# Flamingo block with routed splines on one core: residual rows in four slots, two buffers for normalised rows and context halves, another GpSimd order, three batches kept back from the scatter

## What was changed

x1 is written over x, in one array of four slots, and a slot is loaded anew once its four output rows are stored. `XH`, `CTXH` and `CTXL` get two buffers, so the normalised rows wait for the gather two batches back. GpSimd's order in a step becomes: statistics, two normalised rows, coefficient, y0, centred context, slices, candidates, and at the end the context halves, now of the next batch. The last three batches are not stored in the main loop: their y0 rows stay in SBUF, VectorE copies the spline values into them by the one-hot (`merge`), and SyncE stores the full rows; GpSimd scatters the other 52 row groups. The tail's spline work is cut into ten units, single groups first, and four chunks of placing instead of three.

```diff
@@ -61,6 +62,9 @@
+    def row_slot(self, lag):
+        return self.batch(lag) % 4
...
@@ -164,9 +168,8 @@
-        X = sb("X", [P, 3, R, D], F32)
-        X1 = sb("X1", [P, 3, R, D], F32)
-        XH = sb("XH", [P, R, D], F32)
+        X = sb("X", [P, 4, R, D], F32)
+        XH = sb("XH", [P, 2, R, D], F32)
...
@@ -179,8 +182,8 @@
-        CTXH = sb("CTXH", [P, D], F32R)
-        CTXL = sb("CTXL", [P, D], F32R)
+        CTXH = sb("CTXH", [P, 2, D], F32R)
+        CTXL = sb("CTXL", [P, 2, D], F32R)
...
@@ -290,25 +293,30 @@
+        MASKF = XH[:, 0, 0, 0:KEYS]
+        ONES = XH[:, 0, 0, KEYS:KEYS + P]
-        U = X[:, 0, 0, :]
-        U2 = X[:, 0, 1, :]
-        VFRAC = X[:, 0, 2, :]
-        FIN = X[:, 0, 3, :].rearrange("p (t j) -> p t j", j=DS)
-        BIT = [X[:, 1, 0, 256 * n:256 * (n + 1)].bitcast(U8) for n in range(4)]
-        SEL = [X[:, 1 + n, 1 - n:3 - n, :].rearrange("p i d -> p (i d)").rearrange("p (a c) -> p a c", c=DS)
+        U = XH[:, 1, 0, :]
+        U2 = XH[:, 1, 1, :]
+        VFRAC = XH[:, 1, 2, :]
+        FIN = XH[:, 1, 3, :].rearrange("p (t j) -> p t j", j=DS)
+        BIT = [CC[:, 256 * n:256 * (n + 1)].bitcast(U8) for n in range(4)]
+        SEL = [XH[:, 0, 2 * n:2 * n + 2, :].rearrange("p i d -> p (i d)").rearrange("p (a c) -> p a c", c=DS)
-        FT = [X[:, 2, 2, 128 * n:128 * (n + 1)] for n in range(2)]
-        FT2 = [X[:, 2, 2, 256 + 128 * n:256 + 128 * (n + 1)] for n in range(2)]
-        RANGE = X[:, 2, 3, 0:2 * TT].rearrange("p (t w) -> p t w", w=2)
-        PLACES = [range(0, 8), range(8, 24), range(24, TT)]
+        FT = [CTX[:, 0, 128 * n:128 * (n + 1)] for n in range(2)]
+        FT2 = [CTX[:, 0, 256 + 128 * n:256 + 128 * (n + 1)] for n in range(2)]
+        RANGE = CTX[:, 1, 0:2 * TT].rearrange("p (t w) -> p t w", w=2)
+        PLACES = [range(0, 4), range(4, 12), range(12, 28), range(28, TT)]
+        UNITS = [[0], [1], [2], [3, 4], [5, 6], [7, 8], [9, 10], [11, 12], [13], [14, 15]]
+        UNIT_OF = {g: (u, m) for u, unit in enumerate(UNITS) for m, g in enumerate(unit)}
+        KEPT = 3
...
@@ -437,11 +446,7 @@
-            return X[:, (NB - 1) % 3] if last_at(st, lag) else XH
-        def needs_gathered(st):
-            return st.after(2, 1) and not last_at(st, 2)
+            return XH[:, st.batch(lag) % 2]
...
@@ -472,20 +478,27 @@
+            load_rows(xv, 3)
             def step(st, source):
+                if st.on(-2) and st.after(-2, 3):
+                    sp.wait_ge(ctx_low, st.batch(-2) - 2)
+                    load_context(st.batch(-2))
                 if st.on(2):
-                    slot = st.slot(2)
-                    for i in range(R):
-                        sp.wait_ge(y0_ready, R * st.batch(2) + i + 1)
-                        sp.dma_start(outv[st.batch(2), :, i, :], X1[:, slot, i, :]).then_inc(y_out[slot], 16)
-                if st.on(1) and st.on(-2):
-                    sp.wait_ge(x1_half, 2 * R * (st.batch(1) + 1))
-                    load(source, st.slot(1), st.batch(-2))
+                    b, slot = st.batch(2), st.row_slot(2)
+                    for i in range(R if b < NB - KEPT else 0):
+                        sp.wait_ge(y0_ready, R * b + i + 1)
+                        sp.dma_start(outv[b, :, i, :], X[:, slot, i, :]).then_inc(y_out[slot], 16)
+                if st.on(-2) and st.after(-2, 4):
+                    b, slot = st.batch(-2), st.row_slot(-2)
+                    sp.wait_ge(y_out[slot], 16 * R * (b // 4))
+                    load_rows(source, b)
                 sp.wait_ge(flag_ready, 1).then_inc(g_out, 16)
+                for n in range(4):
+                    sp.wait_ge(x_in[n], 16)
                 with sp.Fori(0, NB) as b:
...
@@ -504,8 +516,12 @@
                 steps(sp, lambda st: step(st, xv))
-            for n in range(3):
-                sp.wait_ge(y_out[n], 16 * R * len(range(n, NB, 3)))
+            for n, b in enumerate(range(NB - KEPT, NB)):
+                for i in range(R):
+                    sp.wait_ge(merged, R * n + i + 1)
+                    sp.dma_start(outv[b, :, i, :], X[:, b % 4, i, :]).then_inc(y_out[b % 4], 16)
+            for n in range(4):
+                sp.wait_ge(y_out[n], 16 * R * len(range(n, NB, 4)))
...
@@ -539,20 +555,22 @@
                     nc.gpsimd.tensor_tensor(R1[:, :], GVE, HALFNEG[:, 0:R], ALU.pow).then_inc(g_rstd, 1)
-                pool.wait_ge(g_again, 48)
+                pool.wait_ge(g_again, 64)
                 pool.wait_ge(no_readout, 1)
             def split_context(st):
-                if st.on(1):
-                    context = CTX[:, st.slot(1), :]
-                    if st.after(1, 1):
-                        wait_apart(pool, o_full, 2 * R * st.batch(1), p_apart)
-                    nc.gpsimd.tensor_scalar(CTXH[:, :], context, 1.0, 0.0, ALU.mult, ALU.add).then_inc(ctx_high, 1)
-                    wait_apart(pool, ctx_high, st.batch(1) + 1, p_apart)
-                    nc.gpsimd.tensor_tensor(CTXL[:, :], context, CTXH[:, :].bitcast(F32),
+                if st.on(0):
+                    b = st.batch(0)
+                    context, high = CTX[:, st.slot(0), :], CTXH[:, b % 2, :]
+                    wait_apart(pool, ctx_mean, b + 1, p_apart)
+                    if b >= 2:
+                        wait_apart(pool, o_full, 2 * R * (b - 1), p_apart)
+                    nc.gpsimd.tensor_scalar(high, context, 1.0, 0.0, ALU.mult, ALU.add).then_inc(ctx_high, 1)
+                    wait_apart(pool, ctx_high, b + 1, p_apart)
+                    nc.gpsimd.tensor_tensor(CTXL[:, b % 2, :], context, high.bitcast(F32),
                                             ALU.subtract).then_inc(ctx_low, 1)
...
@@ -588,11 +606,11 @@
                 if st.on(2):
-                    if needs_gathered(st):
-                        wait_apart(pool, gathered, st.batch(2), p_apart)
+                    if st.after(2, 2):
+                        wait_apart(pool, gathered, st.batch(2) - 1, p_apart)
                     wait_apart(pool, factors, st.batch(2) + 1, p_apart)
                     for i in range(R - 2):
-                        nc.gpsimd.tensor_scalar(normed_rows(st, 2)[:, i, :], X1[:, st.slot(2), i, :],
+                        nc.gpsimd.tensor_scalar(normed_rows(st, 2)[:, i, :], X[:, st.row_slot(2), i, :],
                                                 RR[:, 1, i:i + 1], NMR[:, i:i + 1], ALU.mult,
...
@@ -653,7 +671,8 @@
                             wait_apart(pool, normed_last, st.batch(2) + 1, p_apart)
-                        nc.gpsimd.tensor_scalar(X1[:, k, i, :], X1[:, k, i, :], YA[:, i:i + 1],
+                        rows = X[:, st.row_slot(2), i, :]
+                        nc.gpsimd.tensor_scalar(rows, rows, YA[:, i:i + 1],
                                                 YC[:, i:i + 1], ALU.mult, ALU.add).then_inc(y0_ready, 1)
...
@@ -669,28 +688,28 @@
                 x1_statistics(st)
-                split_context(st)
+                first_rows(st)
                 coefficient(st)
-                first_rows(st)
+                first_output(st)
                 centre_context(st)
                 candidates(st)
-                first_output(st)
+                split_context(st)
                 x_rstd(st)
             pool.wait_ge(idx_ready, 1)
-            for n in range(3):
-                pool.wait_ge(y_out[n], 16 * R * len(range(n, NB, 3)))
-            for t in range(TT):
-                pool.wait_ge(fin_ready, t // 8 + 1)
+            for n in range(4):
+                pool.wait_ge(y_out[n], 16 * R * len(range(n, NB - KEPT, 4)))
+            for t in range(TT - R * KEPT):
+                pool.wait_ge(fin_ready, UNIT_OF[t // 4][0] + 1)
                 nc.gpsimd.indirect_dma_start(
                     FIN[:, t, :], None).then_inc(scattered, 16)
-            pool.wait_ge(scattered, 16 * TT)
+            pool.wait_ge(scattered, 16 * (TT - R * KEPT))
...
@@ -848,13 +867,16 @@
             for g in range(GROUPS):
-                n, half = g // 2 % 2, g % 2
+                half = g % 2
+                u, m = UNIT_OF[g]
+                if g == 0:
+                    act.wait_ge(gathered, NB - 1)
                 act.wait_ge(group_full, g + 1)
                 rows = PS[:, 4 * half:4 * half + 4, :].rearrange("p b (j c) -> p (b j) c", c=2 * GRID)
-                if g >= 4:
-                    act.wait_ge(fin_ready, g // 2 - 1)
-                nc.scalar.activation(SEL[n][:, 64 * half:64 * half + 64, :], rows[:, :, 0:GRID],
+                if u >= 2:
+                    act.wait_ge(fin_ready, u - 1)
+                nc.scalar.activation(SEL[u % 2][:, 64 * m:64 * m + 64, :], rows[:, :, 0:GRID],
                                      ACT.Copy).then_inc(lows_sb, 1)
...
@@ -1291,10 +1314,7 @@
-                    i, h, k = n // 2, n % 2, st.slot(1)
-                    if n == 0 and st.after(1, 3):
-                        dve.wait_ge(y_out[k], 16 * R * st.round(1))
+                    i, h, k = n // 2, n % 2, st.row_slot(1)
...
```

(122 more changed lines are left out.)

9 lines of the change are left out of this document (3 added, 6 removed).

## The program it belongs to

```python
def _forward(x, ...):                      # x: (16, 512, 1024)
    xn = (x - mu) * rsqrt(var + LN_EPS) * ln_gamma + ln_beta
    input_sigs = sign(xf)
    best_cluster = argmax(input_sigs @ cluster_sigs.T)
    tile_idx = argmax(where(in_cluster, input_sigs @ tile_sigs.T, -inf))
    x_slice = take_along_axis(xf, DIMS[tile_idx])             # 16 columns a row
    mn, mx = minimum and maximum of x_slice over ALL rows with the same tile
    u = clip((x_slice - mn) / (mx - mn + 1e-08), 0.0, 1.0 - 1e-06)
    gi = clip((u * GRID).astype(int32), 0, GRID - 1)
    delta = (bases[tile, j, gi] + slopes[tile, j, gi] * (u * GRID - gi)) * output_scale[tile]
    return x + zeros.at[rows, tok_dims].set(delta)

x = x + tanh(g_xattn) * softmax(layernorm(x) @ ctx.T / 32, masked) @ ctx
x = x + tanh(g_ffn) * forward(layernorm(x), ...)
```

## Where the time went without the edit

| quantity | value |
|---|---|
| time, median of 3 runs (range) | 645.73 us (641.25 to 648.3) |
| the profiled execution's own time | 640.55 us |
| its span | 638.8 us |
| mean granted TensorE clock | 0.865 |
| busy: PE, DVE, ACT, POOL | 471.0, 453.0, 357.2, 455.9 us |
| POOL busy / PE busy in the stretch 232 to 264 us (of 32 us) | 27.64 / 28.75 us |
| centred context (L606), once a step | 16 times, first at 10.3 us, last at 418.0 us |

### Its profile

The page is one execution under the profiler, slowest core; times in us unless marked ns, Lnnn a source line. Parts: engine busy times, 40 slices in busy tenths (PEclk is TensorE's granted clock), DMA queues, the critical chain, the costliest instruction groups (busy, mean ns, idle before and its releaser), DMA issues.

```text
span 638.8 us, 10971 instructions
## 1 busy us (share of the span) xinstructions
PE 471.0 (74%) x3574; PEld 379.0 (59%) x3576; DVE 453.0 (71%) x1036; ACT 357.2 (56%) x675; POOL 455.9 (71%) x629
## 2 busy tenths in 40 slices
PE   2998998797989789797979797988736525367000
PEld 1987787787869677686868686868524412122000
DVE  4248586888979797786778787959684658999300
ACT  2557576696959678595858596857537411123000
POOL 2316576889897988979686879887888570577774
PEclk9999698999989999997989899979859656688555
DMA  8604343452707164351516170720303020000000
GB/s 299 212 1 166 132 166 133 166 181 117 286 16 294 66 232 152 146 230 69 224 74 223 75 297 13 287 114 20 132 1 132 25 108 0 4 6 7 6 7 4
DMA packets 19771, 76.98 MB, mean 121 GB/s; under 512 B 6256, under 2 KB 7424, under 8 KB 17664
## 3 DMA queue, kind: packets, MB, share of 16 engines
q1 hardware_dynamic: 17376, 75.73, 30.7%
q0 software_dynamic: 2048, 0.53, 0.4%
q10 hardware_dynamic: 288, 0.00, 0.0%
HBM read 42.17 MB, written 34.08 MB: 119 GB/s over the span
## 4 chain that ended last, share of the span: by engine, by line
PE 62%; POOL 15%; issue 14%; DVE 4%; ACT 2%; DMA 1%; ACTq 0%; POOLq 0%; DVEq 0%
PE PS L945 19%; POOL out_dram L690 10%; PE PS L958 10%; PE PS L924 9%; PE PS L1008 6%; PE PS L1010 5%; PE PS L1009 4%; PE PS L987 2%; PE PS L976 2%; PE PS L974 1%; PE PS L996 1%; DMA G<-in_g_ffn_dram 1%; PE PS L942 1%; ACT JUNK L791 1%; ACT SG L727 1%
## 5 line engine op out<-in xcount | busy, mean ns | idle before, releaser
L727 ACT ACTIVATE SG<-PS,GB 128x512 f16<-128x512 f32 x128 | 99.0, 778 | 108.9 <-PE PS L958 107.7
L1305 DVE SCALAR_TENSOR_TENSOR X<-PS,COEF,X 128x512 f32<-128x512 f32 x128 | 94.5, 741 | 79.7 <-PE PS L1010 78.4
L945 PE MATMUL PS<-CT,XT 128*128 128x128 f32 x1024 | 135.1, 278 | 0.0
L945 PEld LDWEIGHTS PS<-CT,XT 128*128 128x128 f32 x1024 | 124.0, 192 | 3.8 <-issue 3.8
L958 PE MATMUL PS<-IDENT,XH 128*128 128x128 f32 x480 | 81.8, 299 | 22.0 <-issue 22.0
L690 POOL DMA_INDIRECT out_dram<-X,IDX x64 | 64.4, 1006 | 40.6 <-DVE X L1515 21.4
L958 PEld LDWEIGHTS PS<-IDENT,XH 128*128 128x128 f32 x480 | 63.9, 153 | 44.2 <-issue 31.6
L1008 PE MATMUL PS<-CTXH,PTH 128*128 128x512 f32 x128 | 66.8, 522 | 31.3 <-issue 30.0
L1334 DVE COPY_PREDICATED XH<-KBITS,XH 128x1024 f32<-128x1024 int32 (+3 forms) x180 | 84.4, 542 | 3.3 <-DVE XH L1334 0.3
L1352 DVE BATCH_NORM_STATS2 ST<-X 128x6 f32<-128x512 f32 x128 | 81.5, 680 | 4.0 <-DMA X<-in_x_dram 4.0
L656 POOL TENSOR_SCALAR X<-X,YA,YC 128x1024 f32<-128x1024 f32 x64 | 79.4, 1259 | 4.8 <-POOL YC L647 4.8
(11 more groups left out here) (173 smaller groups left out, 901.8 us busy)
## 6 DMA issues: line engine op xcount, KB each, us to landing
X<-in_x_dram SPq DMA_DIRECT2D x16, 2048.0 KB, 9.9
out_dram<-X SPq DMA_DIRECT2D x64, 512.0 KB, 2.9
CTX<-in_ctx_dram SPq DMA_DIRECT2D x16, 512.0 KB, 4.3
out_dram<-X,IDX POOLq DMA_INDIRECT x64, 2.1
SLOPE<-L_ffn_spline_slopes_dram SPq DMA_DIRECT2D x1, 64.0 KB, 4.7
XN<-_L_ffn_spline_bases_dram SPq DMA_DIRECT2D x1, 64.0 KB, 2.3
XN<-L_ffn_spline_slopes_dram SPq DMA_DIRECT2D x1, 64.0 KB, 2.2
G<-in_g_xattn_dram ACTq DMA_DIRECT2D x1, 0.5 KB, 3.0
```

The costliest lines, as they stand in the source:

```text
L727: nc.scalar.activation(out, source, function, **more).then_inc(bank_free, 1)
L945: mm = nc.tensor.matmul(keys[:, i, :], XT[:, c % 4, i * P:(i + 1) * P], CT[:, c, :], start=False, stop=(c == NC - 1 and i == R - 1))
L1305: nc.vector.scalar_tensor_tensor(X1[:, k, i, cols], OB[n % 2], COEF[:, i:i + 1], X[:, k, i, cols], ALU.mult, ALU.add, accum_out=OSUM[:, i, ...
```

## Expected

The prediction took GpSimd's scatters to bound the tail and the recurrence through x1 the main loop, with GpSimd having little to spare. It summed 645.7 - 20 (tail) - 12 (loop) = 613 us, range 600 to 626 us.

## On the chip

The edit saved 5.3% of the run time.

The changed kernel takes 611.46 us (median of 4 runs, 610.31 to 612.43) where the kernel before takes 646.82 us (median of 4, 641.25 to 648.3): a ratio of 0.9468 with a 95% interval of 0.9406 to 0.953. The profiled execution took 610.56 us, its span is 608.7 us (before: 640.55 and 638.8 us), and the mean granted clock is 0.896 (before 0.865). In two later sets of runs the kernel before had medians of 641.19 and 641.48 us, and against these the gain is 30 us and not 35 us.

What follows compares the result with a forecast made beforehand.

Steps and rivals of the forecast that it cites:

- 20 us from the tail: Tail: fewer scatters by GpSimd and earlier first spline values would together make the tail about 20 us shorter.
- 12 us from the loop: Main loop: 1 us less in each step would give about 12 us over the steady steps.
- The path through x1: Main loop: x1 whole, statistics, context halves (about 3.9 us with waits), normalised rows, transposes and readouts, next x1 whole.
- both of TensorE's waits go: Main loop: TensorE's 1.6 us waits before the first readout and before the first transpose should both go.
- About 2 us a step to spare on GpSimd: Main loop: GpSimd, busy 27.6 of 32 us, has only about 2 us to spare in a 27.2 us step.
- 1 us a step out of 3: Main loop: counted gain of 1 us a step, not 3, as GpSimd has little to spare and centred context gets later.
- The prediction's 27.2 us for a step: Main loop before the change: a step lasts (418.0 - 10.3) / 15 = 27.2 us.
- About 12 us over the steady steps: Main loop: the total gain forecast from 1 us less a step, about 12 us.
- 52 scatters, 68 us: Tail: GpSimd's 52 remaining scatters would take 68 us, 15.7 us less than 64 scatters, ending at 610 us.
- its case for the other side: GpSimd's chain bounds the loop, 16 steps each 1.5 us longer, merges double, no tail gain: 650 us; slower by over 1%, 0.02.
- the first unit: Tail: half as large with smaller placing, so the first spline values should come about 5 us earlier.
- The range and the chances: Whole kernel: 600 to 626 us; faster by over 1% 0.94, within 1% 0.04, slower by over 1% 0.02.

## Review

### Why the prediction was right in its sum and wrong in both terms

The time, 611.5 us, lies in the range given, and the forecast was 613 us (645.7 - 20 - 12 is 613.7). But the two terms of the sum, 20 us from the tail and 12 us from the loop, measured 12.5 and 17.6 us in the two traces.

**The main cause.** The time falls because GpSimd no longer makes the high and low halves of the context (1.05 and 2.6 us) between the statistics of x1 and the normalised rows, which TensorE waits for, but at the end of its step and for the next batch. With only their place in the order put back, the changed kernel takes 645.2 instead of 611.5 us, 33.7 us more; with the y0 pass in its old place the same move is worth 40.3 us (640.15 against 599.88 us). The price is paid in two ways, in TensorE's waits and in a lower granted clock behind them. Over the twelve full steps of the loop (from the fourth centring of a context to the sixteenth, when the pipeline is filled) the halves ahead cost the changed kernel 29.0 us, 21.6 us of it as TensorE's busy time for the same matmuls (clock 0.90 instead of 0.97) and 7.3 us as its idle time; with the y0 pass in its old place they cost 37.3 us, 14.9 us of it busy and 22.4 us idle time. The second cause is the tail, with 52 instead of 64 scatters and a smaller first unit: put back to the old tail, the kernel takes 626.35 us, so it is worth 14.9 us. Against these stand two losses. The y0 pass directly behind the first rows costs 11.6 us (with it behind the candidates the kernel takes 599.9 us), and the new slots and buffers, with GpSimd's old order, make the loop 13.1 us longer than the kernel before has it. Along this path the spans of the traces change by +13.1 us (slots and buffers, loop), -12.5 us (new tail), -42.7 us (halves to the end) and +12.0 us (y0 pass forward), together -30.1 us, which is the difference of the two spans.

**The path through x1: right. That both of TensorE's waits go: only one did.** The prediction said that the loop turns on x1 whole, statistics, halves, rows, transposes and readouts, and that TensorE's waits of 1.6 us ahead of the first readout and of 1.6 us ahead of the first transpose would go. The first went. The second shrank to about 0.7 us a step (6.3 + 2.3 us from 40 to 400 us). In their place came one of 2.2 us for the centred context, of which the prediction said only that it gets later. So TensorE's idle time in the twelve full steps fell by 3.3 us only, from 39.3 to 36.0 us. In the page's chain of the work that ended last TensorE's share fell from 62% to 13% of the span, and GpSimd's rose from 15% to 45%.

**About 2 us a step to spare on GpSimd, so 1 us a step out of 3: the step that failed in the loop.** That GpSimd's work bounds the changed loop was right: with 1.2 us of it left out in each step the kernel came down by 11.9 us, and a step with a granted clock of 1.00 from end to end (a full-clock step) from 27.8 to 27.2 us. But GpSimd had less to spare. In a full-clock step of the kernel before it is idle for 3.8 us, and the only wait for another engine in it is one of 0.8 us; the rest are short gaps between its own operations, and 3.26 us of idle time are left in the changed step, which has no such wait. So a full-clock step got only 0.1 us shorter, 27.8 instead of 27.9 us. The prediction's 27.2 us for a step was itself a mean with two short steps of the filling pipeline in it; full steps took 27.9 us at full clock and 29.3 us on average.

**"About 12 us over the steady steps": met by luck.** The twelve full steps gave 12.2 us, 1.0 us each, as forecast, but 8.9 us of it is TensorE's busy time at a higher mean clock (0.97 instead of 0.95), which was in no step of the working. The filling and the drain, of which the prediction had nothing, gave another 5.3 us.

**The y0 pass moved forward: a loss that the prediction did not price.** In the two steps before the running extremes begin, TensorE's wait for the centred context and the clock make 28.5 and 27.2 us of what takes 24.7 us each with y0 behind the candidates, 6.2 us in all. Ten further steps, with GpSimd as the bound in either order, differ by 3.4 us, and the filling and the drain by 2.8 us. GpSimd is busy for 24.7 us a step in these ten steps with either order. The pass's place does change how long operations of VectorE last: the maximum over the extremes has a median of 2.60 us in the changed kernel, where it mostly runs beside the low half of the context, 1.23 us where y0 stands behind, and 0.69 us with the halves ahead. The page GPSIMD Engine Reference of the Trainium skill, section Key points, says that GpSimd shares its SBUF interfaces with VectorE and contends with instructions that have two SBUF inputs or run in a two-port mode; this operation has two inputs in SBUF, and the trace agrees.

**The price of TensorE's idle time: missing.** The prediction counted a wait at its length. With the halves ahead, TensorE waited 3.4 us in one piece in each full step, the granted clock fell from 1.00 to 0.50 behind the wait for some 6 us, and over the twelve full steps the same matmuls took 325.3 us of busy time at a clock of 0.90; with the halves last it was 303.7 us at 0.97. In the kernel with both orders put back, a step with 3.5 us of TensorE's idle time took 31.00 us at a clock of 0.89 and one with the same idle time 27.96 us at 1.00. What makes the clock fall in one step and not in another was not settled.

**"52 scatters, 68 us": the step that failed in the tail.** The prediction took 1.31 us for each scatter, with the gap behind it, from the kernel before. The 52 scatters took 80.0 us from the first start (522.85 us) to the last end (602.87 us), where the 64 took 83.6 us. Six of them, beside the merges, took 2.05 instead of 0.96 us, together 6.5 us longer; one beside the spline's placing took 3.64 us; and one waited 3.05 us for its values. With the stores held back until all scatters were done, the six were as slow, so it is not the stores; what runs beside them is the merges. The merges come at 1.19 us each and a scatter with its gap at 2.36 us, two merges. The prediction had VectorE's merges and GpSimd's scatters side by side at their single prices; in its case for the other side the merges got twice as long, but it was the scatters that did. What was underrated on the other side is the first unit: its values came 11.8 us after the maximum that opens the tail instead of 19.6 us, 8 us earlier instead of 5 us. So the tail gave 7.9 us by its earlier start, 3.6 us by the scatters and 1 us at the end.

**The range and the chances** rested on the sum, and its errors of +7.5 and -5.6 us cancelled. That the time came out near the forecast was luck.

### What to carry to other kernels

On the cycle that sets the pace an operation can cost its length and a lower clock behind it: 3.8 us of GpSimd's work moved off the cycle gave 34 to 40 us over the loop, 15 to 22 us of it as shorter busy time of TensorE. Compare steps at the same granted clock before naming the bound, and compare stretches with the same matmuls in them: a mark that moves within the step shifts time between loop and drain. Where a change moves several things, try the orders one by one: here the winning move was tied to one that lost 11.6 us, and the slots and buffers, put in without the new order, were a loss. And two engines' work put side by side in a tail must be priced as a pair, VectorE's copies with GpSimd's scatters above all.

### What the runs showed of the hardware

- Beside twelve predicated copies of VectorE, one behind the other with no wait between them (128x1024, mask of 16 bits, 1.19 us each), six of GpSimd's indirect DMA issues took 2.05 us each instead of 0.96 us, with and without stores in flight. Beside predicated copies of the same size with a mask of 8 bits, with short waits between them (1.25 us), most scatters took 0.96 us. Whether the mask, the layout of the copy or the missing gaps do it was not tried.
- The same tensor operation of VectorE, 128x512 with both inputs in SBUF, took 0.69 us in every step with the halves ahead, and 2.60 us beside a GpSimd operation of 2.4 us in the changed kernel. An operation of GpSimd on 4 columns, mostly of 0.5 us, once took 3.24 us beside VectorE's gathering copies (308.4 us in the changed kernel).
- Of the 290 us from 100 to 390 us TensorE was idle for 32.6 us in the kernel before, 32.5 us with only the halves ahead and 34.0 us with both orders put back, and the granted clock was 0.95, 0.90 and 0.91. In the first this time comes mainly in two pieces of 1.6 us a step, in the others in one piece of 3.4 and 3.9 us. So nearly the same idle time went with different clocks.
